# The last stretch of a fused transformer and expert kernel: expert 0 moved into the last period, the other experts' products in two rows, and the final affines grouped on GpSimd

## What was changed

Expert 0's down product, ReLU and up product move from the tail into the last period, and its tanh to the head of the tail. Expert 1's down product takes the place that expert 0's had. All four tiles of unit 62's down product now stand ahead of the transpose for unit 63, and only expert 1's up product stands between that transpose and unit 63's feed-forward products. The down products of experts 2 to 7 stand in one row and their up products in another behind it; each expert has its own ReLU buffer (8 instead of 2), and the PSUM banks are dealt anew. ScalarE does all ReLUs and norms before the silu table is loaded, then all six silus. The statistics of the final norm stand in another order on VectorE. GpSimd does the final gain and bias of sequences 3, 4 and 5 in one group, between the gates of sequences 0 and 1 and those of 2, 3 and 4; sequence 5's gain and bias leave VectorE.

```diff
-        fin_mul, fin_ready, fin_gated = ([sem(f"{n}_pool"), sem(f"{n}_dve")] for n in ("fin_mul", "fin_ready", "fin_gated"))
+        FIN_POOL, GATE_POOL = 6, 5
+        fin_gated = [sem("fin_gated_pool"), sem("fin_gated_dve")]
 
...
         ew_up = sb("ew_up", [HID + 1, SEQS, D])
-        e_hid = sb("e_hid", [HID + 1, 2, S])
+        e_hid = sb("e_hid", [HID + 1, SEQS, S])
         st_x = sb("st_x", [P, SEQS * TT, 6])
...
 
-        e_up_bank = tuple(by_tile(v) for v in (att_flat, kq_tail[0], t_ps[:, :], kq_tail[1], up_tail[1], up_tail[0],
-                                               kq_tail[0], att_flat))
+        e_up_bank = tuple(by_tile(v) for v in (kq_tail[0], att_flat, up_tail[1], up_tail[0], kq_tail[0], att_flat,
+                                               t_ps[:, :], kq_tail[1]))
 
...
             elif i == 4:
+                pe.wait_ge(s["gate_a"], 1)
+            elif i == 5:
                 pe.wait_ge(s["gate_a"], 2)
-            elif i == 5:
-                pe.wait_ge(s["gate_a"], 1)
-            elif i > 5:
-                pe.wait_ge(s["gated"], i - 5)
+            elif i == 6:
+                pe.wait_ge(s["z1lo_s"], UNITS)
+            elif i == 7:
+                pe.wait_ge(s["gelu"], (UNITS - 1) * FC + 3)
             nc.tensor.matmul(e_down_bank[i][0:HID, :], ew_down[:, w, :], zf_fm[:, w, :], start=True, stop=True).then_inc(s["e_down"], 1)
...
             act.wait_ge(s["e_down"], i + 1)
-            if i >= 2:
-                act.wait_ge(s["e_up"], i - 1)
-            nc.scalar.activation(e_hid[0:HID, i % 2, :], e_down_bank[i][0:HID, :], ACT.Relu,
+            nc.scalar.activation(e_hid[0:HID, i, :], e_down_bank[i][0:HID, :], ACT.Relu,
                                  bias=eb_down[:, w:w + 1]).then_inc(s["e_hid_s"], 1)
...
                 pe.wait_ge(s["const_ready"], CONSTS)
+            elif i == 1:
                 pe.wait_ge(s["h1_s"], UNITS)
-            elif i == 2:
-                pe.wait_ge(s["z1lo_s"], UNITS)
-            elif i == 3:
-                pe.wait_ge(s["gelu"], (UNITS - 1) * FC + 3)
             if i < TANH:
...
             for t in range(TT):
-                last = nc.tensor.matmul(e_up_bank[i][:, t, :], e_hid[:, i % 2, t * P:(t + 1) * P], ew_up[:, w, :],
+                last = nc.tensor.matmul(e_up_bank[i][:, t, :], e_hid[:, i, t * P:(t + 1) * P], ew_up[:, w, :],
                                         start=True, stop=True)
...
             read = pe_bank_job(pe, l, b, p)
+            if p == UNITS - 1:
+                pe_expert_down(pe, 0)
             if proj:
...
                 pe_down(pe, p - 2, (2,))
+            if p == UNITS - 1:
+                pe_expert_up(pe, 0)
             if ln1:
...
             if p == UNITS - 1:
+                act_expert_relu(act, 0)
                 act_norm2(act, p, (b - 3) % SEQS)
...
 
-        def on(w):
-            return (0, w) if w < FIN_POOL else (1, w - FIN_POOL)
-
-        def final_gain(ns, engine, w):
-            i, n = on(w)
-            engine.wait_ge(s["zf_n"], TT * (w + 1))
-            ns.tensor_tensor(z_tm[:, w, :, :], z_tm[:, w, :, :], wide(fin_bc[:, 2, :]), ALU.mult).then_inc(fin_mul[i], 1)
-
-        def final_bias(ns, engine, w):
-            i, n = on(w)
-            engine.wait_ge(fin_mul[i], n + 1)
-            engine.wait_ge(s["fin_rows"], 2)
-            ns.tensor_tensor(z_tm[:, w, :, :], z_tm[:, w, :, :], wide(fin_row[:, 1, :]), ALU.add).then_inc(fin_ready[i], 1)
+        def gated_by(w):
+            return (0, w) if w < GATE_POOL else (1, w - GATE_POOL)
+
+        def pool_final_affine(pool, w, gain=True, bias=True):
+            if gain:
+                pool.wait_ge(s["zf_n"], TT * (w + 1))
+                nc.gpsimd.tensor_tensor(z_tm[:, w, :, :], z_tm[:, w, :, :], wide(fin_bc[:, 2, :]), ALU.mult).then_inc(s["fin_mul"], 1)
+            if bias:
+                pool.wait_ge(s["fin_mul"], w + 1)
+                pool.wait_ge(s["fin_rows"], 2)
+                nc.gpsimd.tensor_tensor(z_tm[:, w, :, :], z_tm[:, w, :, :], wide(fin_row[:, 1, :]), ALU.add).then_inc(s["fin_ready"], 1)
 
...
         def final_gate(ns, engine, w):
-            i, n = on(w)
+            i, n = gated_by(w)
             gate_ready(engine, w)
-            engine.wait_ge(fin_ready[i], n + 1)
+            engine.wait_ge(s["fin_ready"], w + 1)
             ns.tensor_tensor(gate_tm[:, w], gate_tm[:, w], z_tm[:, w], ALU.mult).then_inc(fin_gated[i], 1)
...
         def final_residual(ns, engine, w):
-            i, n = on(w)
+            i, n = gated_by(w)
             engine.wait_ge(fin_gated[i], n + 1)
...
                     pool_period(pool, L - 1, b)
-                final_gain(nc.gpsimd, pool, 0)
-                final_bias(nc.gpsimd, pool, 0)
-                final_gain(nc.gpsimd, pool, 1)
+                pool_final_affine(pool, 0)
+                pool_final_affine(pool, 1, True, False)
                 pool_period(pool, L, 0)
-                final_bias(nc.gpsimd, pool, 1)
+                pool_final_affine(pool, 1, False, True)
                 pool_period(pool, L, 1)
-                final_gain(nc.gpsimd, pool, 2)
-                final_bias(nc.gpsimd, pool, 2)
+                pool_final_affine(pool, 2)
                 pool_last_affine(pool, 5)
-                for w in range(FIN_POOL):
-                    if w > 2:
-                        final_gain(nc.gpsimd, pool, w)
-                        final_bias(nc.gpsimd, pool, w)
+                for w in range(2):
+                    final_gate(nc.gpsimd, pool, w)
+                    final_residual(nc.gpsimd, pool, w)
+                for w in range(3, FIN_POOL):
+                    pool_final_affine(pool, w)
+                for w in range(2, GATE_POOL):
                     final_gate(nc.gpsimd, pool, w)
...
                 pe_up(pe, last - 1, UNITS, range(FC))
-                pe_expert_down(pe, 0)
-                pe_down(pe, last - 1, (0, 1, 2))
+                pe_expert_down(pe, 1)
+                pe_down(pe, last - 1, range(TT))
                 pe_z1_transpose(pe, last, UNITS)
-                pe_expert_down(pe, 1)
-                pe_down(pe, last - 1, (3,))
-                pe_expert_up(pe, 0)
+                pe_expert_up(pe, 1)
                 pe_up(pe, last, UNITS, range(FC))
-                pe_expert_up(pe, 1)
                 pe_down(pe, last, range(TT))
-                pe_expert_down(pe, 2)
-                pe_expert_down(pe, 3)
-                pe_expert_up(pe, 2)
-                pe_expert_down(pe, 4)
-                pe_expert_up(pe, 3)
-                pe_expert_down(pe, 5)
-                pe_expert_up(pe, 4)
-                pe_expert_up(pe, 5)
-                pe_expert_down(pe, 6)
-                pe_expert_down(pe, 7)
-                pe_expert_up(pe, 6)
-                pe_expert_up(pe, 7)
+                for i in range(2, SEQS):
+                    pe_expert_down(pe, i)
+                for i in range(2, SEQS):
+                    pe_expert_up(pe, i)
 
...
                 p = UNITS
+                act_expert_tanh(act, 0)
                 act_gelu(act, p - 2, range(FC))
...
                 act_rstd(act, p, True, True, False)
-                act_expert_relu(act, 0)
+                act_expert_relu(act, 1)
                 act_z1_hi(act, p - 1)
                 nc.scalar.preload_act_table_set("gelu_and_others")
-                act_expert_relu(act, 1)
                 act_gelu(act, p - 1, range(FC))
-                act_expert_tanh(act, 0)
                 act_expert_tanh(act, 1)
...
                 act_tail_rstd(act, 1, S_F3, S_W6)
+                act_expert_relu(act, 2)
                 act_tail_norm(act, 3, S_F3, 1)
-                act_tail_rstd(act, 2, S_W7, S_W7)
-                act_expert_relu(act, 2)
+                act_tail_rstd(act, 2, S_W7, S_F5)
                 act_expert_relu(act, 3)
+                act_expert_relu(act, 4)
                 act_tail_norm(act, 4, S_F4, 1)
-                act_expert_relu(act, 4)
-                act_tail_rstd(act, 3, S_F5, S_F7)
-                nc.scalar.preload_act_table_set("silu_and_others")
                 act_expert_relu(act, 5)
-                act_expert_silu(act, 2)
                 act_tail_norm(act, 5, S_F5, 2)
-                act_expert_silu(act, 3)
                 act_expert_relu(act, 6)
                 act_expert_relu(act, 7)
-                for i in range(4, SEQS):
+                act_tail_rstd(act, 3, S_F6, S_F7)
+                nc.scalar.preload_act_table_set("silu_and_others")
+                for i in range(2, SEQS):
                     act_expert_silu(act, i)
...
                 dve_final_norm(dve, 2)
-                dve_tail_stats(dve, S_F3, z_tm[:, 3], s["y_s"], 4)
                 dve_shift(dve, p, True, True, False)
                 dve_norm1(dve, p, last)
+                dve_tail_stats(dve, S_F3, z_tm[:, 3], s["y_s"], 4)
+                dve_z1_lo(dve, last)
+                dve_expert_gate(dve, 0)
```

(18 more changed lines are left out.)

## What the kernel has to compute

```python
def layer(h, p):
    q = phi(h @ wq + bq); k = phi(h @ wk + bk); v = h @ wv + bv     # 16 heads of 8
    kv = einsum('bshd,bshm->bhdm', k, v)
    z = 1.0 / (einsum('bshd,bhd->bsh', q, k.sum(axis=1)) + 1e-06)
    att = einsum('bshd,bhdm,bsh->bshm', q, kv, z).reshape(b, s, d)
    h = ln(h + att @ wo + bo, g1, be1)
    y = gelu(h @ w1 + c1) @ w2 + c2
    return ln(h + y, g2, be2)

def expert_ffn(x):                      # x: (8, 512, 128)
    z = layernorm(x) * ln_g + ln_b
    probs = softmax(batchnorm(mean(z, axis=1)) @ Wr + br)
    idx = argmax(probs); gate = probs[idx]
    h = relu(z @ W_down[idx] + b_down[idx])          # 128 -> 64
    return (h @ W_up[idx] + b_up[idx]) * gate        # 64 -> 128

xn = layernorm(x)
s = layernorm(8 layers of xn) * gf + bef
out = x + s * silu(expert_ffn(xn))
```

## The kernel as it stood

| what | value |
|---|---|
| time, median of 3 runs | 856.59 us (856.33 to 857.17) |
| the profiled execution's own time | 854.89 us |
| its span | 853.2 us |
| busy share PE / DVE / ACT / POOL | 95% / 90% / 86% / 48% |
| from 825 to 835 us: PE, DVE, ACT, POOL busy | 8.72, 8.84, 7.01, 2.16 us |
| from 835 to 845 us: the same | 7.80, 7.39, 5.82, 9.50 us |
| from 845 us to the end of the span: the same | 0, 2.42, 0, 4.73 us |
| granted clock of TensorE, 815 to 825 and 825 to 835 us | 1.00, 0.62 |

### Profiler output for the unedited kernel

The page is one execution under the profiler, slowest core; times in us unless marked ns, Lnnn a source line. Parts: engine busy times, 40 slices in busy tenths (PEclk is TensorE's granted clock), DMA queues, the critical chain, the costliest instruction groups (busy, mean ns, idle before and its releaser), DMA issues.

```text
span 853.2 us, 19244 instructions
## 1 busy us (share of the span) xinstructions
PE 809.6 (95%) x5914; PEld 734.4 (86%) x5914; DVE 766.1 (90%) x2672; ACT 736.2 (86%) x1315; POOL 411.1 (48%) x393
## 2 busy tenths in 40 slices
PE   5698999999999999999999999999999999999885
PEld 4588899999999999999999999999999999988652
DVE  6988999989899899999899899999999898999865
ACT  2589999989998899989998899988999899988764
POOL 5234445445544454445444544445453544465656
PEclk9899999999999999999999999999999999999985
DMA  5300100000010100101010100101010000000001
GB/s 149 90 2 2 44 2 19 17 16 30 2 35 2 44 2 5 31 11 35 1 36 2 45 1 1 35 2 44 2 35 2 2 2 1 7 21 1 1 27 74
DMA packets 26264, 18.76 MB, mean 22 GB/s; under 512 B 4354, under 2 KB 22195, under 8 KB 26164
## 3 DMA queue, kind: packets, MB, share of 16 engines
q1 hardware_dynamic: 25300, 16.95, 7.2%
q10 hardware_dynamic: 864, 0.59, 0.3%
HBM read 15.43 MB, written 2.10 MB: 21 GB/s over the span
## 4 chain that ended last, share of the span: by engine, by line
PE 79%; DVE 10%; ACT 6%; issue 3%; POOL 2%; DMA 0%; POOLq 0%; ACTq 0%; DVEq 0%
PE down_ps L762 21%; PE att_ps L723 6%; PE small_ps L693 6%; PE up_ps L752 5%; PE up_ps L754 5%; PE up_ps L753 5%; PE t_ps L671 4%; PE t_ps L730 4%; PE kq_ps L683 3%; PE kq_ps L684 3%; PE kq_ps L685 3%; DVE z_lo L1042 2%; ACT z_hi L913 2%; PE up_ps L714 2%; PE small_ps L701 2%
## 5 line engine op out<-in xcount | busy, mean ns | idle before, releaser
L762 PE MATMUL down_ps<-w_use,hid 128*128 128x128 f32 x2048 | 259.7, 275 | 0.2 <-ACT hid L864 0.2
L762 PEld LDWEIGHTS down_ps<-w_use,hid 128*128 128x128 f32 x2048 | 243.9, 192 | 2.1 <-ACT hid L864 1.2
L1060 POOL TENSOR_TENSOR res_ffn<-z_tm,g_ffn 128x512 f32<-128x512 f32 x64 | 81.8, 1278 | 241.6 <-DVE k_e L1173 235.8
L1049 POOL TENSOR_TENSOR res_att<-z_tm,g_att 128x512 f32<-128x512 f32 x64 | 82.5, 1289 | 153.1 <-DVE h L1000 153.1
L864 ACT ACTIVATE hid<-up_ps 128x512 f32<-128x512 f32 x192 | 113.6, 593 | 23.0 <-PE up_ps L754 15.6
L1012 DVE BATCH_NORM_STATS2 st<-h 128x6 f32<-128x128 f32 x504 | 107.4, 276 | 0.1
L919 ACT ACTIVATE z_tm<-h,shift,rstd 128x128 f32<-128x128 f32 x248 | 101.5, 483 | 1.9 <-DVE shift L1029 1.9
L752 PE MATMUL up_ps<-z_hi,w_hi 128*128 128x512 f32 x192 | 86.3, 449 | 1.7 <-ACT hid L864 1.7
L1063 POOL TENSOR_TENSOR res_ffn<-res_ffn,ffn_row 128x512 f32<-128x512 f32 x64 | 84.1, 1314 | 5.0
L1052 POOL TENSOR_TENSOR res_att<-res_att,att_row 128x512 f32<-128x512 f32 x64 | 82.4, 1287 | 5.0
L683 PE MATMUL kq_ps<-w_kq_hi,zq_hi 128*128 128x256 f32 x256 | 81.8, 320 | 1.5 <-DVE zq_lo L956 1.5
(11 more groups left out here) (225 smaller groups left out, 1969.1 us busy)
## 6 DMA issues: line engine op xcount, KB each, us to landing
raw_w<-in_L_attn_W SPq DMA_DIRECT2D x15, 256.0 KB, 4.3
out_y<-gate_tm SPq DMA_DIRECT2D x8, 256.0 KB, 2.1
bias_bc<-in_L_attn_c SPq DMA_DIRECT2D x7, 256.0 KB, 4.3
x_tm<-in_L_attn_x SPq DMA_DIRECT2D x3, 512.0 KB, 7.9
raw_rows<-in_L_attn_be SPq DMA_DIRECT2D x15, 64.0 KB, 4.1
raw_g<-in_L_attn_g SPq DMA_DIRECT2D x14, 64.0 KB, 3.3
x_tm<-in_L_attn_x SPq DMA_DIRECT2D x2, 256.0 KB, 3.4
raw_rows<-in_L_attn_bo SPq DMA_DIRECT2D x8, 64.0 KB, 3.8
```

Source lines behind the costliest of these rows:

```text
L762: last = nc.tensor.matmul(down_ps[:, t, :], hid[:, j, t * P:(t + 1) * P], w2_use[:, j, :], start=(j == 0), stop=(j == FC - 1))
```

## Expected

The prediction took GpSimd's last queue to set the end. From 856.59 us, 6.4 us there plus 1.0 us for an earlier start less 0.3 us for stores gave 7.1 us gained: 849.5 us, range 847.2 to 852.0.

## Timing with the edit

New time over old: 0.9952, so close to no change.

The changed kernel takes 851.59 us (median of 9 runs, 849.10 to 853.78) beside 856.34 us for the kernel before (9 runs, 854.75 to 857.98). The ratio is 0.9952, with a 95% interval of 0.9939 to 0.9964: by it the kernel is faster by 0.48% or some 4.1 us, where 7.1 us had been forecast (the two medians differ by 4.75 us). On the 856.59 us that the forecast starts from, the ratio gives 852.5 us, where 849.5 us was forecast. Three of the nine runs took 849.1 to 849.3 us and the other six 851.3 to 853.8 us; the granted clock was 0.987 in the three and 0.979 to 0.985 in the six. What separates them isn't shown, and the profiled execution is one of the slower ones. The profiled execution of the changed kernel took 852.55 us, its span is 850.8 us.

A forecast was written before the change was run, and what follows sets the result against it.

The forecast's parts named there:

- GpSimd sets the end, and the gain and bias operations move into its idle time: Tail: four gain and bias operations move into GpSimd's 7.88 us of idling, so it ends at 843.6, 6.4 us earlier.
- The tail's start moves earlier: Last period into tail: the first silu starts earlier as expert products move on TensorE, 1.0 us gained net.
- The chain of statistics from that residual to the last root keeps its length: VectorE's statistics, unit 63's residual (820.85) to last root (831.93): the new order leaves the length unchanged.
- The stores cost 0.3 us more: End of the span: stores that now follow each other closely cost 0.3 us.
- The sum: Whole kernel: 6.4 us from GpSimd's end plus 1.0 us from the earlier start less 0.3 us for stores, 7.1 us.
- The way to slower that was named: Last period: expert 0's work delays the chain, silus start some 7 us later, about 858.5 us; chance of slower 0.04.

## Review

### Why the kernel got faster, but by less than forecast

The main cause of the measured gain is the tail: GpSimd's last queue is 6.4 us shorter, and from the transpose in the last period to the end of the span the profiled execution took 46.9 us instead of 53.8 us. The main cause of the shortfall is outside the tail: the fill of the row of ones for the ReLU buffers grew from 1x1024 to 1x4096 elements with the number of buffers, from 0.94 to 3.50 us on GpSimd, and it holds VectorE in the first layer. With that one line changed in the kernel before, it took 858.10 us beside 855.32 us (ratio 1.0027, 1.0015 to 1.0039). With the fill moved to the start of the changed kernel, where GpSimd only waits, its ratio to the kernel before went from 0.9952 to 0.9914 (0.9899 to 0.9929), which on the 856.59 us of the forecast is 849.2 us. That this lies so near the forecast of 849.5 us is in part luck: in the profiled execution the edit also spared VectorE 1.4 us of holds that the kernel before has in the same place, and for which the forecast had no term.

A unit is one sequence in one layer, 64 in all; the places below are read from one profiled execution of each kernel.

- **GpSimd sets the end, and the gain and bias operations move into its idle time: 6.4 us.** Right. From expert 2's gate to GpSimd's last result it took 14.9 us before and 8.5 us after, one pair of operations at 1.71 and 1.59 us beside VectorE's. The six operations moved are 7.6 us of work rather than the 6 us stated (1.27 us each), and they fitted: GpSimd was done with them 1.48 us before the gate. VectorE ended 1.0 us ahead of GpSimd, as said. But the order is not enough: with GpSimd's order changed alone in the kernel before, the gain was 3.0 us (ratio 0.9965, 0.9953 to 0.9978), as expert 4's silu came at 842 us and VectorE waited 2.43 us for expert 5's and ended at 849 us.
- **The tail's start moves earlier by 1.0 us net.** Up to unit 63's residual this was right (4.50 us late in the last period, 3.25 us at the residual, so 1.25 us gained). Most of it did not reach the silus.
- **The chain of statistics from that residual to the last root keeps its length.** Wrong by 1.4 us: it took 11.1 us before and 12.5 us after (824.10 to 836.57). One instruction of 128x8 elements, the shift for sequences 3 and 4, took 1.19 us instead of 0.17 us, as it started 0.1 us behind a GpSimd product (824.83 to 826.09) and ended with it. The rest is some 0.4 us; the shift of sequence 5 now stands inside the chain. Of the 1.0 us forecast, 0.4 us was left at expert 2's gate.
- **The stores cost 0.3 us more.** They did not: 3.2 us from GpSimd's end to the end of the span before, 3.1 us after.
- **The sum had no term for anything ahead of the last period.** This is the step that failed. The change does not act in the last 60 us alone: the changed kernel was 4.6 us late at the third unit's attention products (59.05 against 54.46 us) and stayed so to the last period (4.50 us). Of it, 1.2 us stood ahead of the fill and is not its work. VectorE's copy of 4 elements per partition, which opens the layer's affine instructions, was held behind the fill and took 3.24 us; past both fills the kernel was 2.9 us late, so 1.7 us more than ahead of it. The last 1.7 us came after that, where the granted clock from 24 to 34 us was 0.66 instead of 1.00 and eight attention products took 2.07 instead of 1.16 us. In the timed runs the fill is worth 2.3 us (alone in the kernel before, about 1 us on either side), 2.6 us (filled in pieces in the changed kernel) or 3.3 us (filled at the start; by the intervals of the two ratios, an estimate, some 1.7 us on either side for these two). The tail's 6.9 us less these 2.3 to 3.3 us leave 3.6 to 4.6 us, and 4.1 us was measured.
- **The way to slower that was named**, expert 0's work delaying the last period and the silus starting 7 us late, did not come: relative to the last period, expert 2's gate started 0.4 us earlier than before.

The hold fits what the Trainium skill describes in "SBUF — State Buffer", section "Who interferes with whom": VectorE in a mode that uses both ports and GpSimd share a pair of ports, and "Whoever issues first gets the shared pair for the whole instruction". The traces agree in the times: the copy ended 0.04 us after the fill in both kernels that had the long one in the first layer, at 3.24 and 3.47 us, and took 0.17 us where nothing on GpSimd, or only an instruction of 0.13 us, ran beside it. That it ran in such a mode no trace shows.

What stays open is how much of the lower clock's cost belongs to the fill. The clock was 0.66 in this stretch in both kernels with the long fill in the first layer and 1.00 in the kernel before and in the two with the fill moved or cut up; but in the kernel before with only GpSimd's order in the tail changed, and so with the short fill, it was 0.83 there, and 1.3 us was lost between 21 us and the third unit, beside 1.7 us in the changed kernel.

### What to carry to other kernels

When a buffer grows, look for what initialises it: the fill of one partition with 4096 elements took 3.50 us on GpSimd, the fill of 128 partitions with 128 elements each 0.20 us. Idle time on GpSimd does not make a long instruction there free: look at what VectorE starts beside it. Here its small TENSOR_SCALAR instructions waited for the fill to end, while statistics and a product beside the same fill kept their times. When a change gains less than its own stretch shows, compare the two timelines at a few fixed places from the start on, and find where the lateness first appears.

### What the runs showed of the hardware

- A GpSimd fill of one partition took 0.52 us for 512, 0.94 us for 1024 and 3.50 us for 4096 f32 elements: 2.56 us for the last 3072, or 0.83 ns for each. The fill of 128x128 elements took 0.20 us.
- A VectorE TENSOR_SCALAR of 4 elements per partition took from 0.15 to 3.47 us, by what GpSimd was doing when it started. A fill that writes one partition of 128 held it as long as it ran.
- Beside the same fill of 3.50 us, VectorE's statistics took 0.87 us and a product of 128x4 elements 0.13 us, as without it; a TENSOR_SCALAR of 128x4 took 0.58 instead of 0.17 us and ended with the fill.
- Lateness at the third unit was carried unchanged through the next 745 us (744.9 to 745.1 us in six executions).
- The granted clock fell to the lower level within 24 to 34 us in three of the six executions, two with the long fill in the first layer and one with the short one; eight attention products then took 1.92 to 2.07 us instead of 1.16 us.
